# Reordering the prologue of a two-layer interaction kernel, with the diagonal moved to the end of layer 1

## The diff under test

SyncE loads the first slot of the second operand, the first slot of the first, and the first four of 17 weight blocks, then the rest in the order of use; the diagonal's input comes after all slots of tile 0, and the diagonal's input of tile 1 after `w2`. VectorE sums the weights in two parts and makes its three chunks of unit 0 one by one, each with a semaphore of its own, and TensorE uses them one by one. The diagonal product becomes the last instead of the first of layer 1, on GpSimd and on TensorE, in every tile; relu waits for it. The copies of units 0 to 2 of step 0 come ahead of the first relu on ScalarE.

```diff
--- before.py
+++ after.py
@@ -131,11 +131,14 @@
         w1_loaded = sem("w1_loaded")
         w1_summed = sem("w1_summed")
         w2_loaded = sem("w2_loaded")
-
+        w1_rest_loaded = sem("w1_rest_loaded")
+
+        x_first = [sem(f"x_first{a}") for a in range(BLK)]
         xa_loaded = [sem(f"xa_loaded{i}") for i in range(2)]
         xb_loaded = [[sem(f"xb_loaded{i}{b}") for b in range(BLK)] for i in range(2)]
         diag_loaded = sem("diag_loaded")
         operand_ready = sem("operand_ready")
+        zv_first = sem("zv_first")
         zv_ready = sem("zv_ready")
         zg_ready = sem("zg_ready")
         z_used = sem("z_used")
@@ -203,8 +206,10 @@
                 return v
 
             def load_slot(g, parity, slot):
-
-                loaded = xb_loaded[parity][slot - BLK] if slot >= BLK else xa_loaded[parity]
+                if slot >= BLK:
+                    loaded = xb_loaded[parity][slot - BLK]
+                else:
+                    loaded = x_first[slot] if fixed(g) and g == 0 else xa_loaded[parity]
                 sp.dma_start(xs[:, parity, slot, :], xp[g, slot]).then_inc(loaded, DMA)
 
             def load_h(g, parity, stored, made):
@@ -226,23 +231,27 @@
                     sp.dma_start(dst[0:FEAT], xg[0:FEAT, :]).then_inc(diag_loaded, DMA)
                     sp.dma_start(dst[FEAT:DIAG], xg[odd:FEAT:2, :]).then_inc(diag_loaded, DMA)
 
-            for slot in range(BLK + 1):
+
+            load_slot(0, 0, BLK)
+            load_slot(0, 0, 0)
+            sp.dma_start(w1s[:, 0:BLK, :], w1[:, 0:BLK, :]).then_inc(w1_loaded, DMA)
+            sp.dma_start(w1t_s[:, 0:BLK, :], w1t[:, 0:BLK, :]).then_inc(w1_loaded, DMA)
+            for slot in range(1, BLK):
                 load_slot(0, 0, slot)
-            sp.dma_start(w1s[:, :, :], w1).then_inc(w1_loaded, DMA)
-            sp.dma_start(w1t_s, w1t).then_inc(w1_loaded, DMA)
+            load_slot(0, 0, BLK + 1)
+            sp.dma_start(w1s[:, BLK:, :], w1[:, BLK:, :]).then_inc(w1_rest_loaded, DMA)
+            sp.dma_start(w1t_s[:, BLK:, :], w1t[:, BLK:, :]).then_inc(w1_rest_loaded, DMA)
+            for slot in range(BLK + 2, SLOTS):
+                load_slot(0, 0, slot)
             load_diag(0)
-            for slot in range(BLK + 1, SLOTS):
-                load_slot(0, 0, slot)
             sp.dma_start(bias_s[:, :], bias).then_inc(weights_loaded, DMA)
             sp.dma_start(wfc_s[:, :, :], wfc).then_inc(weights_loaded, DMA)
             sp.dma_start(bfc_s[:, :], bfc).then_inc(weights_loaded, DMA)
-            for slot in range(BLK + 1):
+            for slot in range(SLOTS):
                 load_slot(1, 1, slot)
+            sp.dma_start(w2s[:, :, :], w2).then_inc(w2_loaded, DMA)
             sp.wait_ge(zd_ready, 1)
             load_diag(1)
-            for slot in range(BLK + 1, SLOTS):
-                load_slot(1, 1, slot)
-            sp.dma_start(w2s[:, :, :], w2).then_inc(w2_loaded, DMA)
             load_h(0, 0, STORE_DMAS * DMA, None)
             def step(s, parity, half):
                 if is_last(s):
@@ -286,9 +295,9 @@
                                           accum_out=pooled[:, layer, g, b:b + 1])
                 last.then_inc(done, 1)
 
-            def layer1_end(g, s, parity, half):
-
-                act.wait_ge(z_used, number(s, ONE - 1) + 1)
+            def layer1_end(g, parity, half):
+
+                act.wait_ge(zd_used, g + 1)
                 if not (fixed(g) and g == 0):
                     act.wait_ge(h1_stored, g * (STORE_DMAS * DMA))
                     act.wait_ge(h1_pooled, g)
@@ -321,7 +330,6 @@
                 act.wait_ge(xb_loaded[0][b], SLOT_DMAS * DMA)
                 fill(-1, b, BLK + b, 0)
             act.wait_ge(weights_loaded, W_DMAS * DMA)
-            layer1_end(0, -1, 0, 0)
 
             def step(s, parity, half):
                 last = is_last(s)
@@ -330,14 +338,20 @@
                         act.wait_ge(xb_loaded[1 - parity][i],
                                     (half + 1 + (1 if parity else 0)) * (SLOT_DMAS * DMA))
                         fill(s, i, BLK + i, 1 - parity)
+                        if fixed(s) and s == 0 and i == BLK - 2:
+                            layer1_end(0, 0, 0)
                         continue
-                    if i == ONE:
-                        act.wait_ge(xa_loaded[parity], (half + 1) * (BLK * SLOT_DMAS * DMA))
+                    if i == ONE and fixed(s) and s == 0:
+                        for a in range(BLK):
+                            act.wait_ge(x_first[a], SLOT_DMAS * DMA)
+                    elif i == ONE:
+                        act.wait_ge(xa_loaded[parity], (half + (1 if parity else 0))
+                                    * (BLK * SLOT_DMAS * DMA))
                     fill(s, i, i - ONE, parity)
                     if i == ONE + 1 and not (fixed(s) and s == 0):
                         layer2_end(s - 1, s)
                     if i == ONE + BLK and not last:
-                        layer1_end(s + 1, s, 1 - parity, half + (1 if parity else 0))
+                        layer1_end(s + 1, 1 - parity, half + (1 if parity else 0))
 
             run(act, step)
             act.wait_ge(z_used, number(PAIRS - 1, UNITS - 1) + 1)
@@ -371,17 +385,28 @@
                                   operand[buffer][:, :].unsqueeze(1).broadcast_to((P, many, W)),
                                   ALU.mult).then_inc(zv_ready, 1)
 
+
             dve.wait_ge(w1_loaded, 2 * DMA)
-            dve.tensor_tensor(w1s[:, :, :], w1s[:, :, :], w1t_s, ALU.add).then_inc(w1_summed, 1)
-            dve.wait_ge(xa_loaded[0], BLK * SLOT_DMAS * DMA)
-            for i in range(ONE):
+            dve.tensor_tensor(w1s[:, 0:BLK, :], w1s[:, 0:BLK, :], w1t_s[:, 0:BLK, :], ALU.add
+                              ).then_inc(w1_summed, 1)
+            dve.wait_ge(operand_ready, 1)
+            many = chunks(0)
+            for a in range(many):
+                dve.wait_ge(x_first[a], SLOT_DMAS * DMA)
+                dve.tensor_tensor(z[:, 0, a, :], xs[:, 0, a, :], operand[0][:, :], ALU.mult
+                                  ).then_inc(zv_ready if a == many - 1 else zv_first, 1)
+            dve.wait_ge(w1_rest_loaded, 2 * DMA)
+            dve.tensor_tensor(w1s[:, BLK:, :], w1s[:, BLK:, :], w1t_s[:, BLK:, :], ALU.add
+                              ).then_inc(w1_summed, 1)
+            for i in range(1, ONE):
+                if i == RING - 1:
+                    dve.wait_ge(w1_summed, 2)
                 make(-1, i, 0)
 
             def step(s, parity, half):
                 for i in range(first_unit(s), UNITS):
                     if i == 0:
-                        dve.wait_ge(xa_loaded[1 - parity],
-                                    (half + 1 + (1 if parity else 0)) * (BLK * SLOT_DMAS * DMA))
+                        dve.wait_ge(xa_loaded[1 - parity], (half + 1) * (BLK * SLOT_DMAS * DMA))
                     if i == ONE:
                         dve.wait_ge(h_loaded[parity], (half + 1) * (H_DMAS * DMA))
                     make(s, i, parity)
@@ -411,26 +436,33 @@
                 pool.tensor_tensor(zd[:, :], diag0[:, :], diag1[:, :], ALU.mult
                                    ).then_inc(zd_ready, 1)
 
-            diagonal(0)
-
-            pool.wait_ge(w1_summed, 1)
-            pool.wait_ge(xa_loaded[0], BLK * SLOT_DMAS * DMA)
             for b in range(BLK):
+                if b == 0:
+                    for a in range(chunks(0), BLK):
+                        pool.wait_ge(x_first[a], SLOT_DMAS * DMA)
+                if b == 1:
+                    for a in range(BLK):
+                        pool.wait_ge(x_first[a], SLOT_DMAS * DMA)
+                if b == RING - 1:
+
+                    pool.wait_ge(w1_summed, 2)
                 pool.wait_ge(xb_loaded[0][b], SLOT_DMAS * DMA)
                 make(-1, b, 0, BLK + b, 0)
+            diagonal(0)
 
             def step(s, parity, half):
-                if not is_last(s):
-                    diagonal(s + 1)
                 for i in range(first_unit(s), UNITS):
                     if i < ONE:
-                        nth = (half + 1 + (1 if parity else 0)) * (SLOT_DMAS * DMA)
                         if i == 0:
-                            pool.wait_ge(xa_loaded[1 - parity], nth * BLK)
-                        pool.wait_ge(xb_loaded[1 - parity][i], nth)
+                            pool.wait_ge(xa_loaded[1 - parity],
+                                         (half + 1) * (BLK * SLOT_DMAS * DMA))
+                        pool.wait_ge(xb_loaded[1 - parity][i],
+                                     (half + 1 + (1 if parity else 0)) * (SLOT_DMAS * DMA))
                         make(s, i, parity, BLK + i, 1 - parity)
                         continue
                     if i == ONE:
+                        if not is_last(s):
+                            diagonal(s + 1)
                         pool.wait_ge(h_loaded[parity], (half + 1) * (H_DMAS * DMA))
```

(37 more changed lines are left out.)

## The computation

```python
x0 = x[:, :, None, :]                      # x: (512, 64, 64) float32
h = x
xs = []
for W, b in ((W1, b1), (W2, b2)):          # W: (64, 4096)
    z = (x0 * h[:, None, :, :]).reshape(b_, f0 * f0, d)
    h = jax.nn.relu(jnp.einsum('oc,bcd->bod', W, z) + b[None, :, None])
    xs.append(h)
pooled = jnp.sum(jnp.concatenate(xs, axis=1), axis=2)
return pooled @ Wfc.T + bfc
```

## Baseline

| what | value |
|---|---|
| median time | 1391.35 us |
| the profiled execution's own time | 1392.05 us |
| its span | 1390.2 us |
| TensorE busy | 1354.3 us (97%), 6276 matmuls |
| VectorE busy | 1161.8 us (84%) |
| GpSimd busy | 1183.9 us (85%) |
| ScalarE busy | 545.5 us (39%) |
| TensorE's longest waits | 19.4 us for the first diagonal product, 7.8 us for a `z` of VectorE |
| granted TensorE clock, 40 to 50 us | 0.61 |
| granted TensorE clock, 60 to 160 us | 1.00 |

### Its profile

How to read it: one execution, slowest core, us unless ns; L and a number is a source line. 1 busy time by engine, 2 the same in 40 slices (tenths; PEclk the granted TensorE clock), 3 DMA queues, 4 the chain that set the end, 5 groups by cost and what they waited for, 6 DMA issues and landing times.

```text
span 1390.2 us, 18950 instructions
## 1 busy us (share of the span) xinstructions
PE 1354.3 (97%) x6276; PEld 443.7 (32%) x6276; DVE 1161.8 (84%) x386; ACT 545.5 (39%) x1427; POOL 1183.9 (85%) x420
## 2 busy tenths in 40 slices
PE   4799999999999999999999999999999999999998
PEld 1233333333333333333333333333333333333332
DVE  3788988889888889877899888898888898888985
ACT  1434344334344344343343443443443443433422
POOL 5688988889888889888899888898888898888993
PEclk9899999999999999999999999999999999999999
DMA  9667556666666666566675566765666665666620
GB/s 337 167 170 189 180 163 176 175 176 199 172 167 176 161 196 193 172 158 172 164 200 178 161 175 159 199 192 173 180 169 163 195 188 162 165 178 167 191 72 1
DMA packets 58981, 240.95 MB, mean 173 GB/s; under 512 B 9686, under 2 KB 9686, under 8 KB 54742
## 3 DMA queue, kind: packets, MB, share of 16 engines
q1 hardware_dynamic: 51158, 228.69, 60.0%
q10 hardware_dynamic: 7808, 12.07, 2.6%
HBM read 228.66 MB, written 12.06 MB: 173 GB/s over the span
## 4 chain that ended last, share of the span: by engine, by line
PE 88%; DVE 4%; DMA 3%; issue 3%; ACT 1%; SPq 0%; ACTq 0%; POOL 0%; DVEq 0%; POOLq 0%
PE acc L445 88%; DVE z L370 4%; DMA hrep<-h_scratch 3%; SPq L219 0%; ACT h L315 0%; POOL zd L411 0%; ACT h L285 0%; ACTq L305 0%; SPq L208 0%; PE acc L487 0%; ACTq L303 0%; ACT operand L279 0%; DVE pooled L392 0%; ACT h L345 0%; ACT h L295 0%
## 5 line engine op out<-in xcount | busy, mean ns | idle before, releaser
L370 DVE TENSOR_TENSOR z<-hrep,operand 128x3072 f32<-128x3072 f32 (+1 forms) x256 | 771.4, 3082 | 166.8 <-DMA hrep<-h_scratch 149.4
L445 PE MATMUL acc<-z,w2s 128*64 128x512 f32 x4096 | 884.5, 592 | 3.8 <-ACT h L315 2.6
L403 POOL TENSOR_TENSOR z<-hrep,xs 128x1024 f32<-128x1024 f32 (+1 forms) x256 | 740.2, 2930 | 173.0 <-DMA hrep<-h_scratch 155.4
L279 ACT COPY operand<-xs 128x1024 f32<-128x1024 f32 x384 | 387.9, 1016 | 714.2 <-DVE z L370 452.3
L445 PEld LDWEIGHTS acc<-z,w2s 128*64 128x64 f32 x4096 | 288.6, 137 | 595.2 <-issue 574.4
L445 PE MATMUL acc<-z,w1s 128*64 128x512 f32 x2048 | 449.7, 597 | 7.8 <-DVE z L370 7.8
L370 DVE TENSOR_TENSOR z<-xs,operand 128x3072 f32<-128x3072 f32 (+1 forms) x128 | 390.6, 3084 | 35.9 <-ACT operand L279 27.0
L403 POOL TENSOR_TENSOR z<-xs 128x1024 f32<-128x1024 f32 (+1 forms) x128 | 370.2, 2927 | 0.0
L445 PEld LDWEIGHTS acc<-z,w1s 128*64 128x64 f32 x2048 | 145.8, 138 | 307.3 <-issue 286.9
L285 ACT ACTIVATE h<-h 128x64 f32<-128x64 f32 x256 | 61.7, 242 | 76.2 <-issue 76.2
L411 POOL TENSOR_TENSOR zd<-diag 96x1024 f32<-96x1024 f32 x32 | 76.2, 2380 | 16.9 <-DMA diag<-x 16.9
(11 more groups left out here) (6 smaller groups left out, 1.1 us busy)
## 6 DMA issues: line engine op xcount, KB each, us to landing
xs<-xp SPq DMA_DIRECT2D x256, 512.0 KB, 3.3
hrep<-h_scratch SPq DMA_DIRECT2D x32, 1680.0 KB
diag<-x SPq DMA_DIRECT2D x64, 256.0 KB, 12.7
diag<-x SPq DMA_DIRECT2D x64, 128.0 KB, 13.8
h_scratch<-h ACTq DMA_DIRECT2D x64, 128.0 KB
hrep<-h_scratch SPq DMA_DIRECT2D x32, 240.0 KB
hrep<-h_scratch SPq DMA_DIRECT2D x32, 128.0 KB
h_scratch<-h ACTq DMA_DIRECT2D x64, 56.0 KB
```

What stands on the lines that cost most here:

```text
L279: act.copy(operand[at(s, i)[1]][:, :], xs[:, x_parity, slot, :]).then_inc(operand_ready, 1)
L370: dve.tensor_tensor(z[:, place, 0:many, :], vectors(s, i, parity, 0, many), operand[buffer][:, :].unsqueeze(1).broadcast_to((P, many, W)), ...
L403: pool.tensor_tensor(z[:, place, lo:BLK, :], vectors(s, i, parity, lo, BLK), xs[:, x_parity, slot, :].unsqueeze(1).broadcast_to((P, BLK - ...
L445: mm = pe.matmul(acc[h * FEAT:(h + 1) * FEAT, :], weights[0:count], values[:, h * T:(h + 1) * T], start=first, stop=last)
```

## Measured

Run time stayed within half a per cent, down by 0.35%.

| kernel | median | lowest to highest | runs |
|---|---|---|---|
| before | 1391.51 us | 1390.9 to 1397.05 us | 8 |
| changed | 1387.32 us | 1386.46 to 1388.64 us | 8 |

The ratio is 0.9965, 95% interval 0.9953 to 0.9977: the change saves 4.2 us, 0.3%. The profiled execution after took 1388.64 us, the slowest of its eight, with a span of 1386.8 us, 3.4 us less than the 1390.2 us before.

The account below looks back on a forecast made before the run. TensorE, busy 97% of the span, sets it, so only the start can move: layer 2 starts 10 us earlier, 2.9 us go to slow matmuls, net gain 7 us, giving 1384 us, 8 in 10 between 1378.5 and 1389.

Parts of the forecast that it names:

- The first matmuls start near 8.5 us instead of 19.4: Prologue, layer 1 of tile 0: first chunk, needing 1280 KB, multiplied at about 7 us, TensorE starting near 8.5.
- the assumed 3 us of start-up and 350 KB per us: Prologue loads: with 3648 KB landed at 13.25 before and an estimated 3 us start-up, some 350 KB per us.
- The reason given for the late start before: Prologue before: diagonal product runs at 16.88 because its load stands ahead of three slots; main matmuls start at 21.10.
- The second weight part is summed shortly after it lands, near 15, the matmuls of units 1 to 3 run from 18 to 30 and relu comes at 31: Tile 0, layer 1: second part lands near 15, units 1 to 3 about 18 to 30, relu from 37.12 to about 31.
- From relu to the landing of hrep 18.5 us, as before: Prologue: stores and load keep their distance, 18.5 us from relu to landing, so hrep lands near 49.5.
- The load of hrep becomes the limit and TensorE waits some 7 us: Ahead of layer 2, tile 0: tile 1's layer 1 ends near 46, hrep lands near 49.5, TensorE waits some 7 us.
- After that wait 2.9 us are lost to slow matmuls: Start of layer 2: slow matmuls again, as 58 took 15.43 us where 128 later took 27.63; 2.9 us lost.
- In the steady loop TensorE waits for nobody; loop and end stay: Steady loop and end: no TensorE waits, no change, as the diagonal fits in GpSimd's wait for hrep; slower overall 0.04.
- the forecast had layer 2 start 10.4 us earlier: Layer 2 of tile 0: after a 3.4 us multiply it starts near 53 instead of 63.38, put as 10 us earlier.

## Looking back

### Why the prediction was right in kind and too large by 3 us

Main cause: TensorE begins layer 2 of the first tile 5.7 us earlier (63.38 us, now 57.72), because relu comes 2.8 us earlier (37.12 us, now 34.36) and the operand copies of the second tile now come ahead of it. What sets that start now is the weights, their sum, layer 1, relu, the store of its result, and the load of hrep, which brings it back as the input of layer 2. In the profiled executions 2.6 us of that are lost again to matmuls at the lower clock behind a wait of 7.8 us (1.4 us in a second profiled execution of the changed kernel). A loop free of waits adds 2.0 us, and the last tile loses 1.7 us to the lower clock: 3.4 us less span. The medians fell by 4.2 us (5.4 us in a second set of runs). The forecast was 1384 us; the kernel took 1387.3. That stayed within 0.5% of before, where the forecast had put somewhat more weight on a gain above 0.5% (0.55 against 0.41).

- *The first matmuls start near 8.5 us instead of 19.4.* Right: 8.02; the assumed 3 us of start-up and 350 KB per us give 6.7 us for the first 1280 KB, and they had landed at 6.31. It was also right that TensorE would then starve for the second weight part, so the early start is hardly worth anything. The reason given for the late start before was not right as put: the diagonal product waited at 16.88 us for its load, which stood behind five slots and both weights, not because it stood ahead of three slots.
- *The second weight part is summed shortly after it lands, near 15, the matmuls of units 1 to 3 run from 18 to 30 and relu comes at 31.* This is the step that failed most. The part was there at 13.87, but the sum of 128x832 took 4.35 us, where 128x1088 had taken 1.29 us before; unit 1, the second group of four chunks, started at 20.56 on TensorE and relu came at 34.36. VectorE's sum has both inputs in SBUF, and GpSimd was already in a multiply of its own from 12.87 to 17.33 us. The durations of GpSimd's first three multiplies in the trace (ns, min/median/max) show the other side:

```profile
L428 POOL TENSOR_TENSOR z<-xs x3: 2350/3137/4502, 10.5 to 17.3; 128x1024 f32<-128x1024 f32 x2, 128x2048 f32<-128x2048 f32 x1
```

  The third, of one chunk, took 3.14 us, where one chunk alone takes 2.35: it stood still for 0.8 us, about what the sum needs. So each held the other up in turn. With GpSimd told to wait for the sum, the sum took 1.03 us, relu came at 31.51 and the kernel took 1384.9 us, 2.4 us less; in four executions without that wait the sum took 4.35 or 4.36 us and relu came between 33.52 and 34.98. In the kernel before, GpSimd was idle during the sum. The Trainium skill, page "SBUF — State Buffer", section "Who interferes with whom", says that a VectorE instruction with two SBUF inputs contends with a GpSimd instruction that reads SBUF, that the port pair they share is an exclusive lock, and that issue order decides who blocks. Both traces agree: 4.35 us for a sum issued a microsecond behind GpSimd's multiply, 1.03 us for one issued alone. VectorE's multiplies, whose operand is in PSUM, took 2.27 us beside GpSimd (128x2048), as before.
- *From relu to the landing of hrep 18.5 us, as before.* A little too short: 54.26 - 34.36 = 19.9 us. From relu to the issue of the load took 5.8 us instead of 4.7 (one store issue lasted 1.57 us where it was 0.45 us), the flight 14.1 us instead of 13.8. Layer 2 started at 57.72, not near 53: 3.4 us of that from the late relu, 1.4 us from here.
- *The load of hrep becomes the limit and TensorE waits some 7 us.* Right: 7.81 us. With the operand copies of the second tile put back behind relu, hrep landed no later, but layer 2 started at 62.14 and the kernel took 1389.9 us, so the moved copies are worth 2.6 us on top of the rest. Moved alone in the kernel before, they brought layer 2 forward by 3.2 us (to 60.16), and the time did not differ from before beyond the noise (1392.07 us, ratio 0.9989, interval 0.9975 to 1.0004).
- *After that wait 2.9 us are lost to slow matmuls.* Right in kind, at the upper edge in size: 2.6 us over the first 128 matmuls in one profiled execution, 1.4 us in a second. In the first the granted clock was 0.51 for 5.3 us behind the wait, 14 matmuls where 26 fit into 5.6 us at the full clock. The Trainium skill, page "TensorE: Matmul & The Clock Gate", section "HAM oscillation — how this bites in real kernels", tells of waits for data that let the engine fall back to the lower clock; by that rule, these windows agree. With 16 extra matmuls filling the wait, the clock stayed at 1.00 and the kernel took 1384.9 us, 2.4 us less. Not all of that need be the clock: in the profiled execution of that kernel layer 2 also began 1.3 us earlier, from a cause ahead of the extra matmuls.
- *In the steady loop TensorE waits for nobody; loop and end stay.* Wrong for both, and the errors nearly cancel. In the loop of the kernel before, TensorE had two small waits (1.1 us), and the 29 steps from tile to tile took 2.0 us more than in the changed kernel; in a kernel with only the operand copies moved, seven waits (5.6 us) and 8.0 us more. GpSimd's diagonal product did fit in its new place, but it also moves the load of the diagonal's input away from the load of hrep (from 2.4 us behind it to 14.6 us). The flight of hrep falls from 17.5 to 15.5 us, and the waits vanish. With that load alone moved in the kernel before, the flight was 15.7 us, no wait was left in the loop, and the 2.0 us came back; the time fell by 1.6 us, an interval that includes no change (ratio 0.9991, 0.998 to 1.0003). At the end, the last tile's layer 2 took 29.38 us instead of 27.69, at a granted clock of 0.61 instead of 1.00 behind the same wait of 2.6 us. All six profiled executions whose loop had no waits lost 1.4 to 1.7 us there, the two with waits in the loop nothing; why is not shown.

Put together: the forecast had layer 2 start 10.4 us earlier and 2.9 us lost behind it, 7.5 us, put as 7. The start lacked 4.7 us of that, the slow matmuls cost 0.3 us less, the loop gave 2.0 us and the end took 1.7: 3.4 us in the spans. That the errors of the loop and the end offset each other is luck. With the sum alone repaired the gain was 7.6 us by medians. How the two loads slow each other was not measured, only that the moment of issue decides it.

### What to carry to other kernels

When a prologue is split so that engines start earlier, look at what now runs side by side: a VectorE operation with two SBUF inputs that was alone before may stand for a whole GpSimd instruction, and one wait on GpSimd's side can be cheaper than the overlap. Follow an early start to the next fixed chain (here relu, store, load) and count the slow matmuls after the wait it opens. A semaphore that paces a load also sets which other load it travels with. And do not take a loop to be free of waits because TensorE is 97% busy: compare the time from each tile to the next. Here 42.06 us was the pace without waits, and four longer steps gave 2.0 us away.

### What the runs showed of the hardware

- The same VectorE sum of two SBUF tiles took 4.35 us beside GpSimd and 1.03 us without it, with the DMA engines at full share in both (1.05 and 1.01); the profile shows the longer time as busy.
- A load of 2048 KB took 17.5 us to its first use with a load of 768 KB issued 2.4 us behind it in the same queue, and 15.7 us with that load issued behind the next slot load instead.
- With sixteen calls of throw-away matmul in a wait of 7.8 us, a kernel took 2.4 us less; 1.3 to 2.6 us is what the higher clock gave over the next 128 matmuls.
- Behind two waits of the same 2.6 us, the granted clock was 1.00 in one kernel and 0.61 in another. Behind waits of 7.8 and 7.3 us, two executions of one kernel lost 2.6 and 1.4 us.
